# Node stages of a two-layer graph kernel: other tiles, sums read in place, wider products

## The edit

A node tile now holds 128 consecutive nodes (25 tiles, the last one filled up with zero rows), in groups of four, so that a tile's columns in `acc` lie side by side and are TensorE's operand in place: `stage` and `Z` are gone, and VectorE reads the products straight from PSUM. The transposed inputs come as 128 rows (`x_a`) and 32 rows (`x_b`), and a tile's table row block is one product of 128 columns and one of 32; the self part is made in products of its own, issued after those of the whole table. In the first layer it is added to x at once. The products with `acc` move 128 columns of weights each, most of them zero padding or overwritten by the next product. Mean and variance come from `bn_stats`; normalized rows are written by ScalarE. The angles of all 25 tiles are worked out in one stage on VectorE, out of 25 small products, ahead of the combination; GpSimd adds the scaled self part. The group with the one short tile goes first. The clearing of `acc` is split between GpSimd and ScalarE at the start, and done by groups between the layers. The weights of layer 0 are loaded and scaled in two parts. The edge loops are the same.

```diff
...
         angle, rounded, quot, rest, sign_a, sign_b, sign, sin_r, sin_half = [ang[:, j, :] for j in range(9)]
+        def sums_ps(l, j, k):
+            return PS[0:NP, 2 * (j % 2) + k // 2, (ZC - 6) * (k % 2):(ZC - 6) * (k % 2) + LEAD[l] + D]
+        def product_ps(pair, k):
+            return PS[0:NP, 2 * pair + k % 2, D * (k // 2):D * (k // 2) + D]
...
...
+                t = tiles_of(g)
+                c = slice(NP * t[0], NP * (t[-1] + 1))
+                sp.dma_start(x_a[:, c], x_ta[:, c]).then_inc(s_xa[g], 16)
+            sp.dma_start(wts[0][:, 0:C_HEAD], wts0[:, 0:C_HEAD]).then_inc(s_whead, 16)
+            for g in range(3):
+                load_x_cols(g)
             sp.dma_start(rows_i[:, :, :], dst_rows).then_inc(s_rows, 16)
...
+            for g in range(3, NG):
+                load_x_cols(g)
+            sp.dma_start(XY[:, :, :], x_v).then_inc(s_xld, 16)
+            sp.dma_start(wts[0][:, C_HEAD:C_END], wts0[:, C_HEAD:C_END]).then_inc(s_wts[0], 16)
...
                     gather_body(l, b, False)
                 if l == 0:
...
+                    for j, g in enumerate(ORDER):
+                        t = tiles_of(g)
+                        end = NPAD if t[-1] == NT - 1 else NP * (t[-1] + 1)
+                        pool.wait_ge(s_conv, j + 1)
+                        pool.memset(acc[:, :, NP * t[0]:end], 0.0).then_inc(s_zero, 1)
+            for j, g in enumerate(ORDER):
+                t = tiles_of(g)
+                pool.wait_ge(s_self, j + 1)
...
+            def moved(out_t, pair, k, i):
+                return act.activation(out_t[:, i, :], product_ps(pair, k), ACT.Copy, scale=a_sb[:, i:i + 1])
+            def deviation(l, j):
+                t = tiles_of(ORDER[j])
+                c = slice(t[0], t[-1] + 1)
+                act.wait_ge(s_var, NG * l + j + 1)
+                act.activation(dev[:, c], var[:, c], ACT.Sqrt).then_inc(s_sqrt, 1)
...
+            def normed(l, j):
+                act.wait_ge(s_inv, NG * l + j + 1)
+                for i in tiles_of(ORDER[j]):
+                    ins = act.activation(XY[:, i, :], XY[:, i, :], ACT.Identity, scale=inv_dev[:, i:i + 1],
+                                         bias=offset[:, i:i + 1])
...
+            def table_1(j):
+                act.wait_ge(s_f1, j + 1)
+                for k, i in enumerate(tiles_of(ORDER[j])):
+                    ins = moved(FT, 3, k, i)
+                ins.then_inc(s_fev, 1)
+            def columns_of(j):
+                g = ORDER[j]
+                t = tiles_of(g)
+                n = len(t)
+                act.wait_ge(s_tr, j + 1)
+                act.activation(x_a[:, NP * t[0]:NP * (t[-1] + 1)], PS[:, 4, 0:NP * n], ACT.Copy)
+                r, c = V1 * min(n, 2), -(-n // 2)
+                act.activation(x_b[0:r, g, 0:c, :], PS[0:r, 5, 0:NP * c].rearrange("f (c n) -> f c n", n=NP),
+                               ACT.Copy).then_inc(s_xT, 1)
+            def between_layers():
+                for j in range(NG):
+                    deviation(0, j)
+                    if j > 0:
+                        table_1(j - 1)
+                    normed(0, j)
+                    columns_of(j)
+                table_1(NG - 1)
+                for j in range(NG):
+                    act.wait_ge(s_y1, j + 1)
+                    for k, i in list(enumerate(tiles_of(j)))[0::2]:
+                        ins = moved(Y, j % 3, k, i)
+                    ins.then_inc(s_y1a, 1)
+            def self_scaled(j):
+                act.wait_ge(s_factors, 1)
+                for i in tiles_of(ORDER[j]):
+                    ins = act.activation(Y[:, i, :], Y[:, i, :], ACT.Copy, scale=c_self[:, i:i + 1])
+                ins.then_inc(s_self, 1)
+            def after_layers():
+                act.wait_ge(s_reduced, 1)
                 act.activation(sin_r, rest, ACT.Sin)
                 act.activation(sin_half, rest, ACT.Sin, scale=0.5).then_inc(s_sin, 1)
...
...
...
+                for j in range(3):
+                    self_scaled(j)
+                for j in range(NG):
+                    deviation(1, j)
+                    if j + 3 < NG:
+                        self_scaled(j + 3)
+                    normed(1, j)
+            act.dma_start(x_b[:, :, :, :].rearrange("p g c n -> p (g c n)"), x_tb).then_inc(s_xb, 16)
+            act.dma_start(a_sb[:, :], attr).then_inc(s_attr, 16)
...
+            act.activation(acc[:, 2:4, :].rearrange("q c n -> q (c n)"), zero_col[:, 0:1].broadcast_to([CH, 2 * NPAD]),
+                           ACT.Copy).then_inc(s_acc0, 1)
             act.wait_ge(s_attr, 16)
...
+            for g in range(NG):
+                act.wait_ge(s_f0, g + 1)
+                for k, i in list(enumerate(tiles_of(g)))[0::2]:
+                    ins = moved(FT, g % 3, k, i)
+                ins.then_inc(s_f0a, 1)
...
+                    vec.wait_ge(s_f0, g + 1)
+                    for k, i in list(enumerate(tiles_of(g)))[1::2]:
+                        ins = vec.tensor_scalar(FT[:, i, :], product_ps(g % 3, k), a_sb[:, i:i + 1], None, ALU.mult)
+                    ins.then_inc(s_f0v, 1)
             vec.tensor_scalar(a_ang[:, :], a_sb[:, :], 0.1 / math.sqrt(960), None, ALU.mult)
             vec.tensor_scalar(a_conv[:, :], a_sb[:, :], 1.0 / math.sqrt(960), None, ALU.mult)
...
             vec.tensor_copy(rows[:, 0:NB, 7:8], extra_at[0:1, 4:NS + 4].rearrange("p (b q) -> p b q", q=4)[:, :, 0:1])\
                 .then_inc(s_xtab, 1)
+            vec.wait_ge(s_xld, 16)
+            for g in range(NG):
+                vec.wait_ge(s_y0, g + 1)
+                for k, i in enumerate(tiles_of(g)):
...
+            def node_group(l, j):
+                t = tiles_of(ORDER[j])
+                n = len(t)
...
+                vec.wait_ge(s_conv, NG * l + j + 1)
...
+                    factor = f_conv
+                else:
+                    vec.wait_ge(s_xself, j + 1)
+                    factor = c_conv
+                for k, i in enumerate(t):
+                    ins = vec.scalar_tensor_tensor(out=XY[:, i, :], in0=sums_ps(l, j, k)[:, LEAD[l]:LEAD[l] + D],
+                                                   scalar=factor[:, i:i + 1], in1=XY[:, i, :],
+                                                   op0=ALU.mult, op1=ALU.add)
+                ins.then_inc(s_v, 1)
+                vec.wait_ge(s_v, NG * l + j + 1)
+                for i in t:
+                    ins = vec.bn_stats(stats[:, i, :], XY[:, i, :])
+                ins.then_inc(s_stats, 1)
+                vec.wait_ge(s_stats, NG * l + j + 1)
+                for i in t:
+                    ins = vec.bn_aggr(moments[:, i, :], stats[:, i, :])
+                ins.then_inc(s_mom, 1)
+                mean, square = [moments[:, c, o:o + 1].rearrange("p i o -> p (i o)") for o in range(2)]
+                vec.wait_ge(s_mom, NG * l + j + 1)
+                vec.tensor_scalar(var[:, c], square, 1e-5, None, ALU.add).then_inc(s_var, 1)
+                vec.wait_ge(s_var, NG * l + j + 1)
+                vec.wait_ge(s_sqrt, NG * l + j + 1)
+                vec.reciprocal(inv_a[:, c], dev[:, c]).then_inc(s_newton, 1)
...
+                vec.tensor_tensor(inv_dev[:, c], inv_a[:, c], inv_b[:, c], ALU.mult).then_inc(s_newton, 1)
+                vec.wait_ge(s_newton, n_c + 5)
+                vec.scalar_tensor_tensor(out=offset[:, c], in0=mean, scalar=-1.0, in1=inv_dev[:, c],
+                                         op0=ALU.mult, op1=ALU.mult).then_inc(s_inv, 1)
...
+                    ins.then_inc(s_angle, 1)
+                    vec.wait_ge(s_angle, step[0])
+                vec.wait_ge(s_alpha, 1)
+                then(vec.tensor_tensor(angle, PS[0:NP, 7, 0:NT], a_ang[:, :], ALU.mult))
+                then(vec.tensor_scalar(rounded, angle, 1.0 / math.pi, ROUND, ALU.mult, ALU.add))
+                then(vec.tensor_scalar(quot, rounded, ROUND, None, ALU.subtract))
+                then(vec.scalar_tensor_tensor(out=rest, in0=quot, scalar=-PI_HI, in1=angle, op0=ALU.mult, op1=ALU.add))
...
+                then(vec.tensor_scalar(sign, sign_b, -2.0, 1.0, ALU.mult, ALU.add))
+                vec.wait_ge(s_sin, 1)
+                then(vec.tensor_tensor(sign_a, sin_half, sin_half, ALU.mult))
+                then(vec.tensor_scalar(sign_a, sign_a, -2.0, 1.0, ALU.mult, ALU.add))
+                then(vec.tensor_tensor(c_self[:, :], sign_a, sign, ALU.mult))
+                vec.sem_inc(s_factors, 1)
+                then(vec.tensor_tensor(sign_b, sin_r, sign, ALU.mult))
...
+            def products(l, g, pair, ca, cb):
+                for k, i in enumerate(tiles_of(g)):
+                    pe.matmul(product_ps(pair, k)[:, 0:P], x_a[:, NP * i:NP * i + NP], wts[l][:, ca:ca + P],
+                              start=True, stop=True)
+                for k, i in enumerate(tiles_of(g)):
+                    r = slice(V1 * (k % 2), V1 * (k % 2) + V1)
```

(214 more changed lines are left out.)

393 lines of the change are left out of this document (143 added, 250 removed).

## What the kernel has to compute

```python
x = _layernorm(x + _L0_gnn_ref(x, node_vec1, ...), axis=-1)
x = _layernorm(x + _L1_gnn_ref(x, node_vec1, ...), axis=-1)

# layer 0 (the vector part is treated likewise, each of its 3 components with one 32x32 matrix)
sc = x0 @ Wsc0 * a * inv8                    # self part
f0 = x0 @ Wl1_0 * a * inv8                   # the table that the edges read
mid0 = w0 * f0[edge_src] * sh0               # w = silu(edge_scalars @ Wfc1) @ Wfc2
...
n0 = segment_sum(mid0, edge_dst) / cnt
alpha = scal @ Wa * a * inv96
conv  = scal @ Wl2_s * a * inv96
return sc + alpha * conv
# layer 1: the same with a sum in place of the mean, and
angle = 0.1 * (ms @ W3) * node_attr * (1.0 / np.sqrt(96))
return cos(angle) * sc + sin(angle) * conv
```

## Where the time went without the edit

| | |
|---|---|
| time, median of 3 runs | 2288.7 us (2288.36 to 2289.5) |
| the profiled execution's own time, its span | 2289.55 us, 2287.7 us |
| start to the first scatter product (L850) | 84 us |
| edge loop of layer 0, to its last scatter product | 976 us |
| last scatter product of layer 0 to the first of layer 1 | 149 us |
| edge loop of layer 1 | 980 us |
| last scatter product of layer 1 to the end | 98 us |
| table and self products of one tile (L902, L903) in the first stage | 1.65 us |
| one L902 product of 128 columns (two records) | 0.72 us |
| one turn of five tiles between the layers, on TensorE | 22.6 us |
| one turn of five tiles behind the second loop, on TensorE | 14 us |
| the memset of acc by GpSimd, from 1.8 us on; the first scaling of weights by VectorE (L565) beside it | 10.9 us; ends at 13.2 us |
| busy share of the span | PE 86%, DVE 74%, ACT 69%, POOL 67% |

### One profiled run, no edit

One profiled execution on the slowest core, in us unless ns is written; L12 is line 12 of the kernel. 1 busy time (PEld: TensorE's weight loads), 2 busy tenths in 40 slices (PEclk: granted clock), 3 DMA queues, 4 the chain that ended last, 5 costly groups with the idle time before them and its releaser, 6 DMA issues.

```text
span 2287.7 us, 57338 instructions
## 1 busy us (share of the span) xinstructions
PE 1963.7 (86%) x17116; PEld 1649.5 (72%) x17117; DVE 1684.6 (74%) x4367; ACT 1567.4 (69%) x5405; POOL 1533.3 (67%) x1689
## 2 busy tenths in 40 slices
PE   7599889998898998987768988989889898898863
PEld 4488777777777777776647877777777777777763
DVE  2498888888888888884337888888888888888724
ACT  3387777777777777775636777777777777777665
POOL 2677777777777777772027777777777777777712
PEclk9999999999999999997558999999999999999965
DMA  4333333333333333331013333333333333333301
GB/s 95 101 75 75 73 74 75 75 72 75 75 74 74 75 75 73 74 75 25 14 29 74 76 74 75 74 74 75 75 73 75 75 75 73 75 75 75 72 7 35
DMA packets 154571, 157.55 MB, mean 69 GB/s; under 512 B 89328, under 2 KB 126960, under 8 KB 154405
## 3 DMA queue, kind: packets, MB, share of 16 engines
q0 software_dynamic: 75264, 128.55, 23.2%
q1 hardware_dynamic: 79266, 28.47, 5.5%
HBM read 150.88 MB, written 6.00 MB: 69 GB/s over the span
## 4 chain that ended last, share of the span: by engine, by line
POOL 31%; issue 22%; PE 19%; DVE 11%; DMA 9%; ACT 5%; DVEq 2%; POOLq 1%; SPq 0%; ACTq 0%
POOL e_src L330 31%; DMA e_src<-ftab,idx 8%; PE PS L850 8%; PE PS L920 3%; PE PS L842 2%; PE PS L903 2%; PE PS L833 2%; DVE msg L715 2%; ACT stage L445 2%; PE PS L902 1%; DVE hot L617 1%; DVE t L688 1%; ACT e_sh L419 1%; PE PS L917 1%; DVE p L712 1%
## 5 line engine op out<-in xcount | busy, mean ns | idle before, releaser
L330 POOL DMA_INDIRECT e_src<-ftab,idx x1568 | 1483.1, 946 | 550.2 <-issue 468.8
L850 PEld LDWEIGHTS PS<-hot,msg 128*97 128x97 f32 x12544 | 1136.9, 169 | 300.4 <-issue 174.4
L850 PE MATMUL PS<-hot,msg 128*97 128x97 f32 x12544 | 1196.7, 254 | 157.3 <-ACT msg L426 82.1
L426 ACT ACTIVATE msg<-p,sh 128x64 f32<-128x64 f32 x3136 | 790.7, 335 | 412.4 <-DVE p L712 412.3
L419 ACT ACTIVATE e_sh<-e_src,sh 128x160 f32<-128x160 f32 x1568 | 539.6, 416 | 25.7 <-DMA e_src<-ftab,idx 20.4
L680 DVE TENSOR_TENSOR em<-e_src,PS 128x384 f32<-128x384 f32 x392 | 216.9, 553 | 307.3 <-DMA e_src<-ftab,idx 306.4
L842 PE MATMUL PS<-w_sb,hT 64*128 64x192 f32 x3136 | 369.4, 353 | 56.2 <-DVE hT L672 42.1
L842 PEld LDWEIGHTS PS<-w_sb,hT 64*128 64x128 f32 x3136 | 252.7, 188 | 101.7 <-DVE hT L672 58.1
L833 PE MATMUL PS<-es,w_sb 32*128 32x256 f32 x784 | 277.3, 433 | 7.4 <-DMA es<-es_t 7.4
L403 ACT ACTIVATE sig<-PS 128x256 f32<-128x256 f32 x392 | 144.8, 369 | 138.4 <-PE PS L833 138.3
L688 DVE TENSOR_REDUCE t<-em 128x128 f32<-128x384 f32 x392 | 229.5, 586 | 0.0
(11 more groups left out here) (113 smaller groups left out, 630.8 us busy)
## 6 DMA issues: line engine op xcount, KB each, us to landing
e_src<-ftab,idx POOLq DMA_INDIRECT x1568
es<-es_t SPq DMA_DIRECT2D x196, 64.0 KB
ftab<-FY SPq DMA_DIRECT2D x10, 390.6 KB
idx<-src_t SPq DMA_DIRECT2D x196, 4.0 KB
sh<-sh_t SPq DMA_DIRECT2D x196, 16.0 KB
X<-x_nodes SPq DMA_DIRECT2D x1, 1953.1 KB
nodes_out<-X SPq DMA_DIRECT2D x5, 390.6 KB
w_sb<-wts SPq DMA_DIRECT2D x2, 369.0 KB, 6.4
```

The costliest lines, as they stand in the source:

```text
L330: pool.indirect_dma_start(out=e_src[:, q, u, :], out_offset=None, in_=ftab, in_offset=bass.IndirectOffsetOnAxis(ap=idx[:, half, k:k + 1], ...
L426: ins = act.activation(msg[:, k, u, 1 + m, 0:S0], p1[:, k, u, :], ACT.Copy, scale=sh[:, half, k * U + u, 1 + m:2 + m])
L850: ins = pe.matmul(s_ps(k)[:, c, 0:width], msg[:, k, u, c, :], onehot[:, u, :], start=(u == 0), stop=(u == U - 1))
```

## Expected

Edge loops untouched; TensorE was taken to bound the three node stages (84, 149, 98 us), with ScalarE busy for 51.2 us in the last. 2288.7 less 113 (27, 52, 34) gave 2176, taken as 2182; range 2150 to 2222.

## Measured

New time over old: 0.9416, so faster.

The changed kernel takes 2154.43 us (median of 4 runs, 2152.35 to 2158.5) beside 2288.53 us for the kernel before; the ratio is 0.9416, 95% interval 0.94 to 0.9433. The profiled execution spans 2151.6 us.

| stretch, us | before | after | difference |
|---|---|---|---|
| start to the first scatter product | 83.8 | 58.6 | -25.2 |
| loop of layer 0 | 976.2 | 976.6 | +0.4 |
| between the loops | 148.9 | 89.0 | -59.9 |
| loop of layer 1 | 980.4 | 979.0 | -1.4 |
| behind the second loop | 98.4 | 48.3 | -50.1 |

A forecast was written before the change was run, and what follows sets the result against it.

The forecast's parts named there:

- a reserve of 6 us: Whole kernel: 2182 us taken in place of the summed 2176, since new serial waits (square root, transposes) are easy to miss.
- That a short product costs its weight load, so that widening is free: Node stages at 1.2 GHz: 128 columns cost about 215 ns a record, little more than 32 columns at 200 ns.
- That the full clock would come once the gaps are gone: Node stages: 2.4 GHz taken as likely without gaps, halving a product's time; a middle turn 9 us, against 15 at half.
- The start, -27: Before the first scatter product: products 42 to 20 us, some 5 us less before them by splitting the memset; -27.
- The middle, -52: Between the loops: 4.75 us accumulator copy gone, four-tile turns of 9 us at full clock; about 97 us, -52.
- The other term: Between the loops: the store and gathers of some 22 us, taken as unchanged.
- The end, -34: Behind the second loop: angle stage about 17 us, seven VectorE turns of about 6, tail of 7; about 64 us, -34.
- The way to slower: Wide products at 1.2 GHz, loads unhidden, 0.72 us each: middle 167, end 102, start saves 15; 2296 us; slower 0.02.

## Afterwards

### Why the prediction was right, and where it was not

The main cause of the gain: TensorE now reads the sums where they lie, in products of 128 columns. With a strided copy of each group by ScalarE put back ahead of its products the kernel took 2246.2 us in place of 2154.4; with the products alone put back to the 32 and 65 or 66 columns that they need, 2195.3; with both, 2259.8. So 105 of the 134 us hang on these two, and they act together, through the wait and through the clock. The copies were put back in an order of ScalarE's work of which no other was tried, and with both put back the stage between the layers took 154.3 us, 5.4 more than before the change: 105 is rather too much than too little. The 29 us that are left lie in the start (25.4) and the end (9.0).

**The overall size.** The forecast was 2182 us, the sum of -113 with a reserve of 6 us put back, with a range of 2150 to 2222; it came to 2154.4, -134, near the lower end. The reserve was for waits easily missed and was not needed. The order of the terms was right (middle, end, start: 52, 34, 27 forecast; 59.9, 50.1, 25.2 measured) and the loops stayed within 2 us.

**That a short product costs its weight load, so that widening is free.** The widening was free, as said. At the full clock three products took 0.64 us at 32 columns and 0.67 at 128; at half clock a tile's four products took 1.70 us narrow and 1.71 wide. That is 0.21 us a record of 128 columns, the forecast's 215 ns. One of its supports was misread: the 254 ns of the loop's 97-column product is the mean length of records that overlap. The 12544 records were busy for 1196.7 us, which is 95 ns each. That the weight load is what a short product costs fits the end stage with narrow products, where weight loads were busy for all of 30 us (2140 to 2170 us), but was not varied.

**That the full clock would come once the gaps are gone.** This step failed in its reason. With the gaps gone but the products narrow, the clock fell to half 2 us into the stage without a pause of TensorE there and stayed at half while it was busy for 27 of 29 us; the pause of 1.79 us ahead of the stage is the same in the changed kernel, which kept its clock. With an idle stretch of 6.6 us put ahead and the products wide, the clock came back after about 5 us. So what the products are decides as well as whether they pause. The gaps count too: with a copy before each group's wide products, the clock was granted at 0.60 (1037 to 1110 us) and 0.57 (1110 to 1180 us) on average. The Trainium skill, "TensorE: Matmul & The Clock Gate", Part 1, has the clock set by how busy TensorE has recently been, and the slow state as the default that activity ends. The idle stretch and the recovery agree with it (0.90 us a tile again after 5 us of products); the narrow run does not, if busy is read as the profile's busy time: 27.08 of 29 us at 0.50. Nor does the start stage, 38.7 us without a pause at 1.2 GHz by its durations.

**The start, -27.** The size was right (-25.2), but by luck, as the parts were not. It was said that the products before the store shrink from 42 to 20 us, and that the self part disappears behind store and gathers. The first did happen (19.4 us, 7.7 to 27.05). But table and self part together still take 38.7 us against 41.3, and the loop waits for both, so that store and gathers run beside the self part and not the other way round. This overlap is worth little: with the last store held back until the self part was whole, the start grew by 2.8 us only and was still 22.3 us shorter than before the change. The rest is in the chains of waits. The products end 8.1 us sooner (5.5 of it the earlier begin: the scaling of the weights ahead of them takes 3.5 us in place of 9.2). In the run with the held store the last store takes 1.6 us in place of 7.5, and the fourth gather lands 2.7 us after its issue in place of 10.0. The forecast let the loads "give little back"; in the kernel before, moving the 2 MB load of X ahead of the table alone brought the first scatter product 9.2 us forward in the profiled execution and the median down by 5.4.

**The middle, -52.** Measured -59.9. A turn of four tiles took 7.45 us where 9 was estimated for the full clock. The other term, 22 us from the table to the first scatter product, came out at 32 (1092.3 to 1124.2): the self products stand in it, 19 us of them at 1.2 GHz, and TensorE comes to the loop's first products only behind them. The turns and what leads up to them took 57 us where 75 were allowed. A miss of 18 us one way and one of 10 us the other stand behind the 8 us of this term.

**The end, -34.** The mechanism was right and the terms were too large. The angle stage with its products took 9.3 us (2105.4 to 2114.7) and the scaling of the self part and a table load behind it 4.3, where 17 was said; a turn of VectorE took 4.35 us where 6 was said; the tail 4.7 where 7 was. That is 48.3 us in place of 64, the largest miss of the three terms.

**The way to slower.** It needed wide products that stay at 1.2 GHz with unhidden loads, 0.72 us each. The start shows half of it: 1.2 GHz for 38.7 us, but 0.50 us a product (2.00 for four), a quarter and more below the 0.72 us that a product of the same width took before; that the loads hide behind products of one shape is my reading of it and was not tried. The products with the sums show more: at 1.2 GHz, behind the idle stretch put ahead, a tile's four took 1.71 us where this rival had 2.9. So its price was too high even at half clock; and with the narrow products, which held both later stages at half, the kernel took 2195 us, still 93 below the time before.

What stays open: why the start stage's gapless products of 128 columns, with 32-column ones of 32 rows between them, never reached the full clock. The self products between the layers are the same mixture, and once the clock had fallen ahead of them (after an idle wait of 3.5 us) they too stayed at half, for 22 us from 1089.2 us on, whereas the products with the sums won it back in about 5 us. In the kernel before, 41.3 us of gapless products of 128 columns from 64 rows and 192 columns from 96 rows stayed at half as well, by their durations. So width alone is not the rule; rows, columns and mixture were not varied one by one.

### What to carry to other kernels

Where short matrix products stand in a stage that runs at half clock, try them padded and read the clock of that stretch: here the columns cost 0.03 us in 0.67, and the clock that they kept was worth 41 us. It is a trial and no rule, as other products of 128 columns stayed at half clock in the same kernel. A copy that only reorders an accumulator can cost more than its own time if it stands between products, since the clock of what follows falls too and the engine's other work queues behind it (92 us here, for 14 copies of at most 3.9 us); choose the tiles so that a product can read in place. Keep bulk loads away from the moment when a table is stored and first read, and look there at landing times, not only at the queue's order.

### What the runs showed of the hardware that was not expected

- TensorE's clock fell from full to half in the midst of gapless narrow products (0.64, 0.64, 1.12, 1.22 us for the same three products) and rose again in the midst of wide ones (1.28 to 0.67 us, about 5 us after they began).
- 38.7 us of products without a pause, each of 128 or 32 columns, stayed at 1.2 GHz in the start stage (0.25 us a record of 128 columns), and 22 us of the same between the layers, while the edge loop reached the full clock within 7 us of its first scatter product (32 records in 5.11 us from 58.7, then in 2.92 us from 65.3).
- The profile shows a granted clock of 1.00 until the first recorded change, whatever the durations say; the same eight L910 records took 2.00 us there and 1.16 us in the middle.
- With a 2 MB load beside the first gathers, the fourth landed 9.99 us after its issue, and 2.55 us with the load moved ahead, though the sixteen DMA engines were busy for only 0.42 of the time from 55 to 81 us on average.
